# An edge list walked in two halves, with the first half's seam inside the loop

## The diff under test

The edge list is cut in the middle: each partition walks 208 edges of the first half and then 208 of the second half, in the same 26 turns. The seam of the first half is scanned, read and written back in turns 13 to 16 of the loop, between parts of a loop that is now several loops on each engine. The rows of the first 12 tiles of nodes are known from the first half alone (a check sends other inputs to the general path); GpSimd gathers them right behind its last edge gather, and it reads and writes the second half's seam in between, behind tiles 6 and 9. The fold moves into the loop, and the conversions of the first counts move into the turns of the node pass. The finding of each node's last edge works on two half matrices, and the run rows lie in DRAM as two halves.

```diff
+        self.half = self.run // 2
+        self.middle = P * self.half
+        assert self.chunks % (2 * DEPTH) == 0 and nodes <= self.middle
...
-    whole_p = pl.E // RUN
-    rest_p = pl.E - whole_p * RUN
+    HALF, MID = pl.half, pl.middle
+    late_E = pl.E - MID
+    whole_p = late_E // HALF
+    rest_p = late_E - whole_p * HALF
+    first_turns = turns // 2
+    cut_t = pl.early_tiles
+    assert cut_t < first_turns
...
-        with pool.Fori(1, turns) as i:
-            for u in range(DEPTH):
-                step(DEPTH * i + u, u + DEPTH)
-
-
+        def some_turns(a, b):
+            with pool.Fori(a, b) as i:
+                for u in range(DEPTH):
+                    step(DEPTH * i + u, u + DEPTH)
+
+        some_turns(1, first_turns + 1)
+        for u in range(DEPTH):
+            step(DEPTH * (first_turns + 1) + u, u + DEPTH)
+            if u == 0:
+                seam_rows_pool(pool, 0)
+        some_turns(first_turns + 2, first_turns + 3)
+        for u in range(DEPTH):
+            step(DEPTH * (first_turns + 3) + u, u + DEPTH)
+            if u == 0:
+                seam_back_pool(pool, 0)
+        some_turns(first_turns + 4, turns)
+
+    def upto_half(h):
+
+        return run_dram[0:(MID + 1) if h == 0 else pl.slots + 1, :]
+
+    def seam_rows_pool(pool, h):
+        pool.wait_ge(b2_in, 48)
         for b in range(DEPTH):
-            pool.wait_ge(stored[b], 16 * turns)
-        pool.indirect_dma_start(out=rows[:, 0, 0, :], out_offset=None, in_=run_dram,
-                                in_offset=bass.IndirectOffsetOnAxis(ap=seam_row[:, 0:1], axis=0)
+            pool.wait_ge(stored[b], 16 * first_turns * (h + 1))
+        pool.indirect_dma_start(out=seam_rows[:, 0, :], out_offset=None, in_=upto_half(h),
+                                in_offset=bass.IndirectOffsetOnAxis(ap=seam_row[:, h:h + 1], axis=0)
                                 ).then_inc(seam_in, 16)
-        pool.wait_ge(seam_done, 1)
-        pool.indirect_dma_start(out=run_dram, out_offset=bass.IndirectOffsetOnAxis(ap=seam_row[:, 0:1], axis=0),
-                                in_=rows[:, 0, 1, :], in_offset=None).then_inc(seam_out, 16)
-        pool.wait_ge(seam_out, 16)
+
+    def seam_back_pool(pool, h):
+        pool.wait_ge(seam_done, h + 1)
+        pool.indirect_dma_start(out=upto_half(h), out_offset=bass.IndirectOffsetOnAxis(ap=seam_row[:, h:h + 1], axis=0),
+                                in_=seam_rows[:, 1, :], in_offset=None).then_inc(seam_out, 16)
+
+    def seam_pool(pool, n):
+
+        if n == 0:
+            pool.wait_ge(rows_known, 1)
+            pool.wait_ge(seam_out, 16)
+        if n == 7:
+            seam_rows_pool(pool, 1)
+        if n == 10:
+            seam_back_pool(pool, 1)
+        if n == cut_t:
+            pool.wait_ge(rows_known, 2)
+            pool.wait_ge(seam_out, 32)
...
-        with act.Fori(1, turns - 1) as i:
-            weights(i)
-            sources(i)
-            for u in range(DEPTH):
-                step(DEPTH * i + u, u + DEPTH, True)
+        def some_turns(a, b):
+            with act.Fori(a, b) as i:
+                weights(i)
+                sources(i)
+                for u in range(DEPTH):
+                    step(DEPTH * i + u, u + DEPTH, True)
+
+        some_turns(1, first_turns + 4)
+        folds.turned_act(act)
+        some_turns(first_turns + 4, first_turns + 6)
+        folds.folded_act(act)
+        some_turns(first_turns + 6, turns - 1)
...
-        with pe.Fori(1, turns) as i:
-            for u in range(DEPTH):
-                step(DEPTH * i + u, u + DEPTH)
-                if u == 0:
-                    nodes_of_tile(i - 1)
-
-
-        pe.wait_ge(found, 4)
-        nc.tensor.matmul(countP[0][0:1, 0:4], ones_col[:, 0:1], odd_found[:, :], start=True, stop=True
+        def some_turns(a, b):
+            with pe.Fori(a, b) as i:
+                for u in range(DEPTH):
+                    step(DEPTH * i + u, u + DEPTH)
+                    if u == 0:
+                        nodes_of_tile(i - 1)
+
+        def seam_spread_pe(h):
+            a, b = (0, cut_t) if h == 0 else (cut_t, T)
+            pe.wait_ge(node_done, first_turns * (h + 1))
+            nc.tensor.matmul(termP[0][:, 0:b - a], shiftm[:, 0:P], upto[:, a + 1:b + 1], start=True, stop=False)
+            nc.tensor.matmul(termP[0][:, 0:b - a], shiftm[:, P:2 * P], upto[:, a:b], start=False, stop=True
+                             ).then_inc(shifted, 1)
+
+            for i in range(2):
+                mm = nc.tensor.matmul(termP[1][:, i * P:(i + 1) * P], seam[:, i, h:h + 1].broadcast_to([P, P]),
+                                      w["ident"][:, :], start=True, stop=True)
+            mm.then_inc(seam_spread, 1)
+            pe.wait_ge(maxed, HALF * (h + 1))
+            nc.tensor.transpose(weightP[0][:, 0:P], runs_b[:, DEPTH - 1, 3, :], w["ident"][:, :]).then_inc(last_turned, 1)
+
+        def seam_carry_pe(h):
+            pe.wait_ge(carry_ready, 2 * h + 2)
+            nc.tensor.transpose(weightP[1][:, 0:P], carry[:, :], w["ident"][:, :]).then_inc(carry_turned, 1)
+
+        some_turns(1, first_turns)
+        pe.wait_ge(terms_out, 3)
+        pe.wait_ge(w_done, 4)
+        seam_spread_pe(0)
+        some_turns(first_turns, first_turns + 1)
+        seam_carry_pe(0)
+        some_turns(first_turns + 1, first_turns + 4)
+        pe.wait_ge(seam_done, 1)
+        folds.turned_pe(pe)
+        some_turns(first_turns + 4, first_turns + 6)
+        folds.folded_pe(pe)
+        some_turns(first_turns + 6, turns)
+        pe.wait_ge(folds.done, pl.L)
+        seam_spread_pe(1)
+        seam_carry_pe(1)
+        pe.wait_ge(found, 5)
+        nc.tensor.matmul(nodeP[0:1, 0:5], ones_col[:, 0:1], odd_found[:, :], start=True, stop=True
...
+                    if seam_waits and u == DEPTH - 1 and j == 3:
+                        dve.wait_ge(last_turned, 1)
...
-        with dve.Fori(1, turns) as i:
+        with dve.Fori(1, first_turns) as i:
             turn(i, False)
-
+        with dve.Fori(first_turns, first_turns + 1) as i:
+            turn(i, False, True)
+        seam_chain_dve(dve, 0)
+        rows_known_dve(dve, 0)
+        with dve.Fori(first_turns + 1, first_turns + 2) as i:
+            turn(i, False)
+        seam_dve(dve, 0)
+        with dve.Fori(first_turns + 2, turns) as i:
+            turn(i, False)
+        seam_chain_dve(dve, 1)
+        rows_known_dve(dve, 1)
...
+    def seam_chain_dve(dve, h):
+        dve.wait_ge(seam_spread, h + 1)
         nc.vector.tensor_copy(seam_mask[:, :], termP[1][:, 0:P]).then_inc(seam_step, 1)
-        dve.wait_ge(last_turned, 1)
-        dve.wait_ge(seam_step, 1)
-        nc.vector.tensor_tensor_scan(chain[:, :], seam_mask[:, :], weightP[0][:, 0:P], 0.0, ALU.add, ALU.max
-                                     ).then_inc(seam_step, 1)
-        dve.wait_ge(seam_step, 2)
-        nc.vector.memset(carry[:, 0:1], RESET).then_inc(carry_ready, 1)
-        nc.vector.tensor_tensor(carry[:, 1:P], chain[:, 0:P - 1], termP[1][:, P + 1:2 * P], ALU.add
+        dve.wait_ge(last_turned, h + 1)
+        dve.wait_ge(seam_step, 4 * h + 1)
+        if h:
+            dve.wait_ge(carry_turned, h)
+        nc.vector.tensor_tensor_scan(chains[h][:, :], seam_mask[:, :], weightP[0][:, 0:P],
+                                     chains[0][:, P - 1:P] if h else 0.0, ALU.add, ALU.max).then_inc(seam_step, 1)
+        dve.wait_ge(seam_step, 4 * h + 2)
+        if h:
+            nc.vector.tensor_tensor(carry[:, 0:1], chains[0][:, P - 1:P], termP[1][:, P:P + 1], ALU.add
+                                    ).then_inc(carry_ready, 1)
+        else:
+            nc.vector.memset(carry[:, 0:1], RESET).then_inc(carry_ready, 1)
+        nc.vector.tensor_tensor(carry[:, 1:P], chains[h][:, 0:P - 1], termP[1][:, P + 1:2 * P], ALU.add
                                 ).then_inc(carry_ready, 1)
 
-        dve.wait_ge(shifted, 1)
-        dve.wait_ge(node_done, turns)
-        nc.vector.tensor_tensor(has[:, :], upto[:, 1:T + 1], termP[0][:, 0:T], ALU.is_gt).then_inc(seam_step, 1)
-        dve.wait_ge(seam_step, 3)
-        nc.vector.scalar_tensor_tensor(out=has[:, :], in0=upto[:, 1:T + 1], scalar=float(-1 - pl.slots),
-                                       in1=has[:, :], op0=ALU.add, op1=ALU.mult).then_inc(seam_step, 1)
-        dve.wait_ge(seam_step, 4)
-        nc.vector.tensor_scalar(w["row_of"][:, :], has[:, :], float(pl.slots), float(pl.slots), ALU.add, ALU.min
-                                ).then_inc(seam_step, 1)
-        dve.wait_ge(odd_summed, 1)
-        dve.wait_ge(now_ready, turns)
-        nc.vector.tensor_reduce(odd_found[0:1, 0:1], countP[0][0:1, 0:4], mybir.AxisListType.X, ALU.add
-                                ).then_inc(found, 1)
-        dve.wait_ge(found, 5)
-        nc.vector.tensor_scalar(w["odd"][:, :], odd_found[0:1, 0:1], 1.0, None, ALU.min).then_inc(found, 1)
-        dve.wait_ge(seam_in, 16)
-        dve.wait_ge(carry_turned, 1)
```

(174 more changed lines are left out.)

144 lines of the change are left out of this document (77 added, 67 removed).

## What the kernel has to compute

```python
messages = x[src] * edge_weight[:, None]
agg = jnp.full(x.shape, NEG_INIT, dtype=x.dtype).at[dst].max(messages)
agg = jnp.where(agg == NEG_INIT, jnp.zeros_like(agg), agg)
h = (1.0 + eps) * x + agg
h = h @ w1.T + b1
h = jnp.where(h >= 0, h, LEAKY_SLOPE * h)
out = h @ w2.T + b2
...
for l in range(NUM_LAYERS):
    m = x @ weight[l]
    agg = jax.ops.segment_sum(m[src], dst, num_segments=n_nodes)
    x = _gru_cell(agg, x, w_ih, w_hh, b_ih, b_hh)
return x + node_embed
...
h = jnp.maximum(_layernorm(x, axis=-1), 0.0)
x = x + _L0_gnn_ref(h, edge_index, edge_weight, w1, b1, w2, b2, eps)
h = jnp.maximum(_layernorm(x, axis=-1), 0.0)
x = x + _L1_gnn_ref(h, edge_index, weight, w_ih, w_hh, b_ih, b_hh)
```

## Baseline

| what | before |
| --- | --- |
| time, median of 3 (lowest to highest) | 1059.56 us (1059.03 to 1063.9) |
| profiled execution: its own time | 1058.48 us |
| profiled execution: span | 1056.8 us |
| busy: PE, DVE, ACT, POOL | 698.0, 670.9, 656.2, 441.5 us |
| GpSimd's row gathers of the loop | 416, 402.1 us busy, 967 ns each |
| a row gather, from issue to landing | 2.6 us (median) |
| chain that ended last, largest shares | PE 40%, POOL 25%, issue 19% |

### Profiler output for the unedited kernel

One profiled execution on the slowest core, in us unless ns is written; L12 is line 12 of the kernel. 1 busy time (PEld: TensorE's weight loads), 2 busy tenths in 40 slices (PEclk: granted clock), 3 DMA queues, 4 the chain that ended last, 5 costly groups with the idle time before them and its releaser, 6 DMA issues.

```text
span 1056.8 us, 12948 instructions
## 1 busy us (share of the span) xinstructions
PE 698.0 (66%) x2439; PEld 402.2 (38%) x2439; DVE 670.9 (63%) x1775; ACT 656.2 (62%) x1479; POOL 441.5 (42%) x462
## 2 busy tenths in 40 slices
PE   1354454444444445444444789999999999999993
PEld 1010010010001001001002467787778777777771
DVE  8887777777777777777774673456345643564324
ACT  5876666666666666666663476665656665666630
POOL 2777777777777777777763600000000000000002
PEclk9975556555555555555555799999999999999996
DMA  6533333333333333333332530000000000000015
GB/s 184 152 112 99 105 108 102 100 101 104 109 102 99 102 102 109 103 100 102 102 110 74 143 88 1 1 1 8 1 1 1 8 0 0 0 8 1 1 44 141
DMA packets 58333, 74.70 MB, mean 71 GB/s; under 512 B 11178, under 2 KB 36107, under 8 KB 58302
## 3 DMA queue, kind: packets, MB, share of 16 engines
q1 hardware_dynamic: 44126, 45.27, 13.0%
q0 software_dynamic: 14176, 29.06, 10.7%
HBM read 39.61 MB, written 34.52 MB: 70 GB/s over the span
## 4 chain that ended last, share of the span: by engine, by line
PE 40%; POOL 25%; issue 19%; DMA 5%; DVE 5%; ACT 5%; POOLq 1%; SPq 1%; DVEq 0%; ACTq 0%
PE bank L1591 26%; POOL rows L430 24%; DMA rows<-h_rows,idx 3%; PE bank L1608 2%; PE bank L1613 2%; PE bank L1609 2%; PE bank L1610 2%; PE bank L1611 2%; PE bank L1612 2%; ACT rows L525 1%; DVE xs_run L801 1%; DMA counts<-x_rows 1%; PE bank L1047 1%; ACT xs_run L467 1%; ACT counts L456 1%
## 5 line engine op out<-in xcount | busy, mean ns | idle before, releaser
L430 POOL DMA_INDIRECT rows<-h_rows,idx x416 | 402.1, 967 | 144.7 <-issue 121.6
L579 PE MATMUL bank<-hot_cnt,hot_src 128*128 128x500 bf16 x416 | 207.0, 601 | 291.4 <-DVE hot_cnt L790 287.6
L1591 PE MATMUL bank<-wide,parts 128*128 128x448 f32 x1372 | 288.3, 368 | 0.4 <-ACT parts L1539 0.4
L1591 PEld LDWEIGHTS bank<-wide,parts 128*128 128x128 f32 x1372 | 256.4, 188 | 25.0 <-issue 7.6
L801 DVE SCALAR_TENSOR_TENSOR xs_run<-xs_run,now,rows 128x128 f32<-128x128 f32 x415 | 141.6, 341 | 115.3 <-ACT rows L525 115.3
L579 PEld LDWEIGHTS bank<-hot_cnt,hot_src 128*128 128x128 bf16 x416 | 27.2, 109 | 480.0 <-DVE hot_cnt L790 222.7
L1565 ACT CAST wide<-counts 128x1344 fp32r<-128x1344 uint8 x140 | 181.8, 1312 | 44.3 <-PE bank L1591 40.3
L1888 POOL TENSOR_TENSOR counts<-counts 128x512 f32<-128x512 f32 x5 | 6.7, 1379 | 436.3 <-DMA counts<-x_rows 436.3
L790 DVE TENSOR_SCALAR hot_cnt<-iota_count,now 128x500 bf16<-128x500 f16 x416 | 145.4, 371 | 0.0
L811 DVE TENSOR_TENSOR counts<-bank,counts 128x500 f32 x208 | 140.3, 675 | 7.0 <-PE bank L579 0.2
L1571 DVE CAST wide<-counts 128x896 fp32r<-128x896 uint8 x140 | 85.1, 627 | 81.3 <-PE bank L1591 78.7
(11 more groups left out here) (190 smaller groups left out, 624.9 us busy)
## 6 DMA issues: line engine op xcount, KB each, us to landing
run_rows<-xs_run SPq DMA_DIRECT2D x104, 256.0 KB, 2.0
rows<-h_rows,idx POOLq DMA_INDIRECT x416, 2.6
xs_run<-in_x_dram SPq DMA_DIRECT2D x6, 256.0 KB, 4.9
h_rows<-xs_run SPq DMA_DIRECT2D x6, 256.0 KB
shared<-h_rows SPq DMA_DIRECT2D x6, 256.0 KB, 4.7
xr<-in_x_dram SPq DMA_DIRECT2D x6, 256.0 KB, 4.5
x_rows<-xr SPq DMA_DIRECT2D x6, 256.0 KB, 4.2
h_rows<-h SPq DMA_DIRECT2D x6, 256.0 KB, 2.4
```

The lines of the kernel that those rows point to most:

```text
L430: pool.indirect_dma_start(out=rows[:, b, j, :], out_offset=None, in_=h1_dram, in_offset=bass.IndirectOffsetOnAxis(ap=idx[:, b, j:j + 1], a ...
L579: mm = nc.tensor.matmul(countP[v][:, 0:TW], hot_src[:, u % 2, 2 * v + j, :], hot_cnt[:, 2 * v + j, :], start=(j == 0), stop=(j == 1))
L1591: mm = nc.tensor.matmul(aP[c % 2][:, 0:W], parts[:, t, k, :], wide[:, slot_of(c, j), t % FIVE, :], start=(t == 0 and k == 0), stop=(t == T ...
```

## Forecast, written ahead of the run

It took GpSimd's gather issue, 1.27 us each, to bound the edge loop, and a serial handover to bound what follows. Terms -13.6 + 2.5 + 2 + 2 = -7.1 us gave 1052.5 us, range 1046 to 1061.

## Timing with the edit

The edit saved 0.98% of the run time.

| what | before | after |
| --- | --- | --- |
| time, median (lowest to highest) | 1059.3 us (1057.87 to 1063.9) | 1049.13 us (1047.71 to 1051.85) |
| ratio after to before, 95% interval | | 0.9902 (0.9877 to 0.9926) |
| profiled execution: its own time, span | 1058.48, 1056.8 us | 1047.71, 1046.1 us |
| busy: PE, DVE, ACT, POOL | 698.0, 670.9, 656.2, 441.5 us | 693.2, 678.1, 655.6, 442.2 us |

The change takes 1% off. Timed again in later rounds, the changed kernel stood at 0.9924 (0.9906 to 0.9942). The busy times hardly move: what went is waiting.

The account below looks back on a forecast made before the run.

Parts of the forecast that it names:

- The handover: Behind the edge loop: with seam round trip and folding off the path, VectorE's first node operation begins 13.6 us earlier.
- VectorE's seam and check operations: Behind the loop: VectorE still does these before its first node operation, so it is last and begins near 564 us.
- Two more indirect DMAs in the loop: Inside GpSimd's edge loop: two added transfers at 1.27 us each give back 2.5 us.
- 2 us for setup and loop entries: Estimates: about 1 us of extra small operations in the setup and 1 us for entering the several loops.
- Three count conversions inside the node turns: In the node turns: each takes 0.63 us of VectorE and 1.25 us of ScalarE; some 2 us expected to show.
- The other side: Edge loop: splitting and folding stall GpSimd's ring some 4 us at five places, about 1072 us; slower given 0.11.
- The move of the fold: From the handover into the loop, hidden behind GpSimd's ring of four chunks; counted with the seam in the 13.6 us.

## Afterwards

### Why the prediction was right in direction, and what was off in size

The forecast was 1052.5 us, 7.1 below the kernel before, in a range of 1046 to 1061; measured were 1049.13 against 1059.3 us, and in a repeat 1051.76 against 1058.69.

**The main cause** is that the first 12 tiles' rows are gathered without waiting for the second half's seam (where a node's run goes on from one partition into the next, rows are read, raised and written back). With that alone undone, all gathers late, behind that seam, and everything else of the change left in, the kernel took 1060.63 us against 1059.69 before: ratio 1.0005 (0.9991 to 1.002), nothing left of the gain. There VectorE's first node operation came at 576.86 us, behind 9.42 us of idle time that ended with the gathered rows; in the changed kernel it came at 565.76 with no wait, right behind VectorE's own checks. From VectorE's last add of the loop to that operation it is 15.66 us with the late gathers and 4.76 with the early ones, so they take 10.90 us off.

**The handover, forecast -13.6 us, was the right term.** Between VectorE's last add of the loop and its first node operation the profiles show 19.84 us before and 4.76 after, -15.08. Of this 10.90 belong to the early gathers. The other 4.18 are there with late gathers too: in the profile before, the seam rows reached VectorE 7.22 us after GpSimd's read began, with late gathers after 2.84, and in the two profiles of the changed kernel after 4.39 and 6.47. Why these reads differ is open, and the forecast took the one profile's length as fixed. It also took VectorE's seam and check operations as long as before, about 6 us behind the last add. They became shorter, 4.76 us, chiefly because TensorE multiplied for the seam as soon as its counts were done and no longer behind VectorE's checks: VectorE's wait for these products fell from 2.29 to 0.94 us.

**Two more indirect DMAs in the loop, forecast +2.5 us, with 2 us for setup and loop entries, estimates without a row behind them: fair in sum.** A gather's pitch stayed at 1.27 us, and the last add came 3.22 us later in the first profile of the changed kernel, 4.75 us later (562.53) in the second. The first edge gather started 1.49 and 2.69 us later, and from the first to the last it took 1.53 and 2.16 us longer.

**Three count conversions inside the node turns, forecast +2 us: too much for what can be isolated.** In the kernel with the late gathers, which has the conversions in the turns and whose granted clock was 0.50 from the first group until 598 us (in the kernel before it was 0.50 from 580 to 594), the starts of VectorE's groups lie 6.83, 7.71, 7.72, 6.31, 6.02 us apart; in the kernel before 6.83, 7.71, 6.86, 6.01, 6.03. The first of the three, in the second turn, cost nothing beside TensorE at the low clock; the last cost 0.3 us at the full clock. The third gap is 0.86 us longer; that holds a conversion and a clock that rose later, which can't be parted.

**The node pass as a whole has no fixed length, which the forecast left out.** From VectorE's first node operation to the first long run of count products (TensorE's work of the first gated layer) the changed kernel took 51.02 us in one profile, with TensorE's granted clock at 1.0 from 584 us on, and 621.76 - 567.29 = 54.47 us in another, where it stayed at 0.5 until 592. Not all of these 3.45 us are the clock's: 0.81 lie between the first two groups, where the clock was 0.50 in both and VectorE waited 4.01 instead of 1.77 us for the second half's seam rows. The other 2.64 lie in the groups behind, with TensorE longer at the lower clock. Ten executions of the changed kernel lie at 1047.71 to 1049.39 us (five) and 1050.97 to 1052.96 (five). This spread is as large as the miss: the forecast 1052.5 lies with the upper five, but by luck, for what lengthened the node pass in the slower profile was not the 2 us of conversions that the sum had put there.

**The other side, loop entries and the fold stalling the gathers, did not come.** In 100 to 540 us GpSimd waited 2.1 us for VectorE, less than the 4.0 before.

**The move of the fold (the products of the layers' weights with the gates'), which the forecast took off the path together with the seam, brought nothing measurable.** With the fold put back behind the loop the kernel took 1051.2 us beside 1051.76 for the changed kernel in the same rounds (0.9929 and 0.9924 of the kernel before). It did delay the first node group: counted from VectorE's last add of the loop, the group's copy came after 13.62 us, and after 13.06 in an earlier profile, against 7.43 in both profiles of the changed kernel. In the one the node pass made this up: the granted clock was at 0.75 and 0.89 from 568 to 584 us, against 0.50, and from the first group's copy to the first long run of count products it took 45.4 instead of 51.8 us. In the earlier one it did not: from the last add to those products it took 62.14 us, against 55.78 and 59.23 in the changed kernel. A worth of less than some 2.6 us, an estimate from the two intervals, is not excluded. With late gathers the fold's place made no difference (1060.42 and 1060.63 us): the seam's wait covers it.

**Still open:** whether work on TensorE in the handover raises the clock in every execution, and whether that pays. Five spare products there gave 1047.88 us (0.9903, 0.9882 to 0.9925), an interval that overlaps the changed kernel's; in their profile the time from the last add to the count products, 56.86 us, lies between the changed kernel's two. Open too is what moving the conversions is worth once the rows come early: they were not put back alone.

### What to carry to other kernels

A reduction cut into parts that are finished in order lets the consumer's first part start on what is known; find the wait that ends last at the border (here the round trip of stores, seam read and seam write) and ask which part of the data really depends on it. Work that merely stands beside such a wait (the fold) costs nothing as long as the wait is there, so taking it away alone gains nothing; undo each part by itself before giving it credit. Where TensorE's clock sits at its low level in a latency-bound stage, a difference of a few microseconds between two profiles may be the clock's, so look at the granted clock of the stretch before naming a cause, and at each wait too: count from an event that both share (here the last add of the loop), since the start of the stage moves as well.

### What the runs showed of the hardware

The granted clock in the 50 us behind the loop differed between executions of one and the same program: 0.50 from 584 to 592 us in one profile of the changed kernel and 1.00 in the other (0.50 is the level of 1.2 GHz, 1.00 that of 2.4). The groups of the node pass behind the first took 2.64 us longer in the former, of 1050. In the kernel before, the loop from 200 to 500 us, with TensorE busy 139.08 of 300 us, ran at 0.50; in the changed kernel the same stretch, busy 140.77 us, stands at 0.57. The Trainium skill's page "TensorE: Matmul & The Clock Gate", Part 1, says that "the default state is throttled, and activity releases the throttle", and that the slow start of one kernel varies from run to run and costs under 1% of a typical span. By that page a spread between runs at a kernel's start is to be expected; the runs show one in the middle of a kernel, 2.64 us of 1050 (0.25%) between two profiles. Eight products, put where they delay the first group by 5.6 to 6.2 us behind the loop, did not make the kernel measurably slower; in one of two profiles a higher clock made the delay up, in the other it did not.

The time that an indirect read by GpSimd takes to land was not fixed either. From the start of its read of the last seam's rows to VectorE's use of them it took 7.22 us in the kernel before, 4.39 and 6.47 in the two profiles of the changed kernel, and 2.63 to 2.92 in the five others; no run shows why.
